# Moving dequantization and softmax scaling onto VectorE in a fused four-block kernel

## The chip, the core and the metric

The kernel runs on one core of a Trainium2 chip. Five engines work side by side, each through its own queue in order: TensorE (PE in the profile; its weight loads are PEld), VectorE (DVE), ScalarE (ACT), GpSimd (POOL) and SyncE (SP), which here issues most DMAs. They wait for each other by semaphores. The metric is the device time of one execution in microseconds; lower is better. Before the change the median of three runs is 1127.6 us (1125.81 to 1127.83).

## The reference, cut to what matters

Four residual blocks follow each other on x, 16 x 64 tokens of 512 channels (1024 tokens): a windowed attention, a routed LoRA layer, a rotary attention (32 query heads on 8 key-value heads, head size 128), and a gated feed-forward whose weights are packed in 4 bits. The change touches what is computed for the last two:

```python
# block 3, per batch of 64 tokens and per head
raw = einsum('bhqd,bhkd->bhqk', q, k) / scale
attn = softmax(raw + mask, axis=-1)
out = einsum('bhqk,bhkd->bhqd', attn, v)
x = x + tanh(g_xattn[1]) * (out @ wo)

# block 4, its three weight matrices
w = (qw[:, None, :] >> shifts[None, :, None] & MAXQ).reshape(-1, qweight.shape[1])
W = (w.astype(float32) - z[g_idx].astype(float32)) * scales[g_idx]
```

## The kernel before, in words

Each block is a stage of its own. The third, `rotary_attention`, runs over 4 pairs of key-value heads in 64 steps (`step(b, c)`). A step handles one tile: 128 tokens (two batches) and the four query heads of one key-value head. The steps are a software pipeline. In step n TensorE computes, in this order: the transpose of the probabilities of tile n-2 (`turn`), one projection (`project`), the output projection of tile n-3 (`project_out`, 12 matmuls of 512 columns, since fp32 products are split in three passes of high and low parts), the weighted values of tile n-2 (`weighted`), a second projection, and the scores of tile n+1. A projection is 12 matmuls of 512 columns too. Call j = n mod 4: steps with j = 0 and 1 have two projections of queries or keys, those with j = 2 one such and then one of the values, those with j = 3 none. The last seven steps have no projections.

Around that, per step:

- VectorE: `minimum` (scale, mask and row minimum of the scores), `rotary` (three multiplications by cosine and sine, once per projection of queries or keys), `add` (x plus the gated output projection of tile n-3), `low_out` (the low part `ol` of the weighted values; TensorE's `project_out` waits for it through `ol_ready`), the reciprocals of the row sums, and `unpack_weights` (shift and mask of a unit of the 4-bit weights).
- ScalarE: copies out of PSUM, four exponentials, the high part of a weight piece (`high_piece`) and of the weighted values, four scalings of the exponentials to probabilities, and the conversion of the unpacked integers to float.
- GpSimd: `rotary_sum` after each rotary (L1304, L1308), `low_piece` (L214: the low part of a weight piece, 512 columns for a key or value piece, 1024 columns for the others; steps with n mod 8 from 1 to 6 have one, in the order key, query, query, value, output, output), then subtraction of zeros, multiplication by scales (L885, L893), and the indirect DMA that gathers zeros and scales for the unit two steps on.
- SyncE: loads of weight pieces and packed weights, stores of the dequantized weights.

Dequantization is cut in 43 units, one in each of steps 1 to 43: 32 units of 128 x 344 and 11 of up to 128 x 512. The buffers of a unit are doubled. The order within a step is the order of the code; nothing else sets it. Lines in this section and in the rows below are those of the kernel before.

Of the kernel before, what the change touches and what calls it, by code (L numbers as in the profile page):

```python
# [25 lines left out]
P = 128  # L26
# [803 lines left out]
def unit_shape(u):  # L830

    if u < WIDE_UNITS:
        return P, QCOLS
    return inner(u - WIDE_UNITS), D
# [32 lines left out]
    dve.tensor_scalar(raw, raw, g["nib"][0:rows, 0:1], 15, ALU.logical_shift_right, ALU.bitwise_and).then_inc(g["qn_ready"], 1)  # L867


def weights_to_float(act, g, u):  # L870

    rows, cols = unit_shape(u)
    act.wait_ge(g["qn_ready"], u + 1)
    if u >= 2:
        act.wait_ge(g["w_stored"][u % 2], 16 * (u // 2))
    act.activation(g["dq"][0:rows, u % 2, 0:cols], g["qraw"][0:rows, u % 2, 0:cols], ACT.Copy).then_inc(g["q_used"], 1)


def subtract_zeros(pool, g, u):

    rows, cols = unit_shape(u)
    w = g["dq"][0:rows, u % 2, 0:cols]
    pool.wait_ge(g["q_used"], u + 1)
    pool.wait_ge(g["sz_landed"][u % 2], 16 * (u // 2 + 1))
    pool.tensor_tensor(w, w, g["sz"][0:rows, u % 2, cols:2 * cols], ALU.subtract).then_inc(g["zeros_out"], 1)  # L885


def multiply_scales(pool, g, u):

    rows, cols = unit_shape(u)  # L890
    w = g["dq"][0:rows, u % 2, 0:cols]
    pool.wait_ge(g["zeros_out"], u + 1)
    pool.tensor_tensor(w, w, g["sz"][0:rows, u % 2, 0:cols], ALU.mult).then_inc(g["w_ready"], 1)  # L893


def store_weights(sp, g, u):
# [247 lines left out]
def rotary_attention(nc, a, g):  # L1144
# [40 lines left out]
    with ExitStack() as ctx:  # L1185
# [19 lines left out]
        g["qraw"] = sb("qraw", [P, 2, D], I32)  # L1205
        g["sz"] = sb("sz", [P, 2, 2 * D])
        g["dq"] = sb("dq", [P, 2, D])
        for name in ("qn_ready", "q_used", "zeros_out", "w_ready"):
            g[name] = sem(name)
        for name in ("q_landed", "sz_landed"):  # L1210
            g[name] = [sem(f"{name}{i}") for i in range(2)]
# [81 lines left out]
        @block.gpsimd  # L1293
        def _(pool):
            def rotary_sum(b, sl, p):

                r = NROT * sl + p
                h = sl % NHALF
                pool.wait_ge(rope_a, SLOTS2 * NROT * b + r + 1)
                if sl >= 1:  # L1300

                    pool.wait_ge(sc_done, STEPS2 * b + max(TPH * (sl - 1), 1))
                if p == 0:
                    pool.tensor_tensor(kT[:, h * HALF:(h + 1) * HALF], ra[:, r % 2, :], rb[:, r % 2, :], ALU.add)\  # L1304
                        .then_inc(rope_ready, 1)
                else:
                    turn = lambda buf: buf[:, r % 2, :].rearrange("p (i b t) -> p i b t", i=TPH, b=BT)
                    pool.tensor_tensor(qT[:, h * TPH:(h + 1) * TPH, :, p - 1, :], turn(ra), turn(rb), ALU.add)\  # L1308
                        .then_inc(rope_ready, 1)

            def step(b, c, last=False):
                sl, j = c // TPH, c % TPH
                if projecting(c, last):
                    for p in ROTARY_OF[j]:
                        rotary_sum(b, sl + 1, p)
                due = piece_due(c, last)
                if due:
                    piece, db, odd = due
                    low_piece(pool, g, b + db, odd, piece)
                u = unit_at(step_number(b, c))  # L1320
                if u is not None:
                    subtract_zeros(pool, g, u)
                    multiply_scales(pool, g, u)
                    if u + 2 < Q_UNITS:
                        gather_scales(pool, g, u + 2)

            for p in range(NROT):
                rotary_sum(0, 0, p)
            low_piece(pool, g, 0, 0, O01)
            low_piece(pool, g, 0, 0, O23)  # L1330
            gather_scales(pool, g, 0)
            gather_scales(pool, g, 1)
            for c in range(HEAD):
                step(0, c)
            for b in range(PAIRS - 1):
                for c in BODY:
                    step(b, c)
            for c in BODY:
                step(PAIRS - 1, c, last=True)
            row_scales(pool, g, st)  # L1340

        @block.scalar
        def _(act):
# [36 lines left out]
                    act.activation(part, part, ACT.Exp, scale=-1.0, bias=mn[:, c % 2, u:u + 1],  # L1380
                                   accum_out=sm[:, c % 2, u:u + 1]).then_inc(exp_ready, 1)

            def probabilities(b, c):

                m = step_number(b, c)
                act.wait_ge(rs_ready, m + 1)
                if c >= 2:
                    act.wait_ge(aT_done, m - 1)
                for u in range(GROUPS):
                    last = act.activation(pr[:, c % 2, u * C:(u + 1) * C], s[:, c % 2, u * C:(u + 1) * C], ACT.Copy,  # L1390
                                          scale=rs[:, c % 2, u:u + 1])
                last.then_inc(pr_ready, 1)

            def turned(b, c):
                act.wait_ge(aT_done, step_number(b, c) + 1)
                if c >= 2:
# [9 lines left out]
            def step(b, c, last=False):  # L1406

                sl, j = c // TPH, c % TPH
                if tile_exists(c - 2, last):
                    turned(b, c - 2)  # L1410
                if tile_exists(c, last):
                    exps(b, c)
                due = piece_due(c, last)
                if due:
                    piece, db, odd = due
                    high_part(b + db, piece, odd)
                if tile_exists(c - 2, last):
                    high_out(b, c - 2)
                if projecting(c, last) and j == 2:
                    values_out(b, sl + 1)  # L1420
                if projecting(c, last) and j == 3:
                    values(b, sl + 1)
                if tile_exists(c, last):
                    probabilities(b, c)
                u = unit_at(step_number(b, c))
                if u is not None:
                    weights_to_float(act, g, u)

            for i in range(TPH):
                norm_high(act, g, n, XT, i)  # L1430
# [15 lines left out]
        def _(dve):  # L1446
# [28 lines left out]
                dve.tensor_reduce(mn[:, c % 2, :], s[:, c % 2, :].rearrange("p (u k) -> p u k", u=GROUPS), AX.X, ALU.min)\  # L1475
                   .then_inc(min_ready, 1)

            def one_over_sums(b, c):
                m = step_number(b, c)
                dve.wait_ge(exp_ready, GROUPS * (m + 1))  # L1480
                if c >= 2:
                    dve.wait_ge(pr_ready, m - 1)
                dve.reciprocal(rs[:, c % 2, :], sm[:, c % 2, :]).then_inc(rs_ready, 1)  # L1483

            def low_out(b, c):
                dve.wait_ge(oh_ready, step_number(b, c) + 1)
# [10 lines left out]

            def step(b, c, last=False):
                sl, j = c // TPH, c % TPH
                if tile_exists(c, last):  # L1500
                    minimum(b, c)
                u = unit_at(step_number(b, c))
                units = ROTARY_OF[j] if projecting(c, last) else ()
                for p in units[:1]:
                    rotary(b, sl + 1, p)
                if tile_exists(c - 3, last):
                    add(b, c - 3, last)
                if tile_exists(c - 2, last):
                    low_out(b, c - 2)
                if tile_exists(c, last):  # L1510
                    one_over_sums(b, c)
                for p in units[1:]:
                    rotary(b, sl + 1, p)
                if u is not None and u + 1 < Q_UNITS:
                    unpack_weights(dve, g, u + 1)
# [463 lines left out]
```

## Time and profile before

| | |
|---|---|
| median of 3 runs | 1127.6 us |
| profiled execution, its own time | 1127.6 us |
| span of its instructions | 1125.8 us |
| mean granted TensorE clock | 0.955 |
| PE / PEld busy | 1020.1 us (91%) / 734.5 us (65%) |
| DVE busy | 722.2 us (64%) |
| ACT busy | 426.7 us (38%) |
| POOL busy | 543.8 us (48%) |
| four scalings a step on ACT, L1390 | x256, 68.2 us busy |
| conversion on ACT, L876, from 385 to 900 us | 21.6 us busy in three shapes |
| subtraction and multiplication on POOL, L885 and L893, wide units | 30.1 and 29.7 us busy |

The span is the time from the first to the last instruction; the execution's own time has a little around it. Busy time says how full an engine is, not what the end waits for: that is read from the order of time. The rotary attention stage with its dequantization lies between about 350 and 927 us of the span. Before it come the windowed attention and the LoRA layer, after it the feed-forward.

### The profile page before, as it was taken

The page shows a single profiled execution, that of the slowest core. Times are in us where ns is not written, and L with a number is a line of the kernel's source. Part 1 is how long each engine was busy: PE and PEld are TensorE (multiplying, and loading weights), DVE is VectorE, ACT ScalarE, POOL GpSimd, SP SyncE. Part 2 cuts the span into 40 slices and gives each one's busy share as a digit, 9 for nine tenths or more (in the row PEclk, how much of TensorE's full clock was granted, in tenths as well). Part 3 has the DMA queues.
Part 4 walks back from the last instruction along what each step waited for, and adds up shares of the span by engine and source line. Part 5 has one row for each costly group of instructions (what it writes and reads, how often), then busy time and mean ns, then how long its engine had stood idle before and what let it go on. Part 6 is the DMA issues. An engine that isn't in the chain of part 4 may idle for free. (4 is left out here: it accounts for less than half of the span.)

```text
span 1125.8 us, 13687 instructions
## 1 busy us (share of the span) xinstructions
PE 1020.1 (91%) x4696; PEld 734.5 (65%) x4696; DVE 722.2 (64%) x1101; ACT 426.7 (38%) x1225; POOL 543.8 (48%) x382
## 2 busy tenths in 40 slices
PE   5688888788578999999999999999999977999998
PEld 1333333345356777777777777777777756888787
DVE  4899998858756777777777777765655544232223
ACT  3233332213212454655455545455354533222121
POOL 3466665545524675766657767763333103132121
PEclk9899998868788999999999999999999998999999
DMA  7000000000230333443333434431010006120001
GB/s 268 1 0 1 1 1 1 1 0 20 65 94 11 122 123 95 129 142 99 115 108 123 138 119 150 169 108 48 28 39 2 1 1 185 47 57 15 1 0 75
DMA packets 60965, 75.93 MB, mean 67 GB/s; under 512 B 8445, under 2 KB 44069, under 8 KB 60889
## 3 DMA queue, kind: packets, MB, share of 16 engines
q1 hardware_dynamic: 56032, 57.66, 16.1%
q0 software_dynamic: 4144, 17.04, 4.8%
q8 instruction: 38, 0.62, 0.2%
q10 hardware_dynamic: 720, 0.36, 0.1%
q14 instruction: 31, 0.25, 0.1%
HBM read 64.37 MB, written 10.68 MB: 67 GB/s over the span
## 5 line engine op out<-in xcount | busy, mean ns | idle before, releaser
L1308 POOL TENSOR_TENSOR shared<-shared 128x512 f32<-128x512 f32 x64 | 83.5, 1305 | 147.8 <-DVE shared L1461 147.1
L1380 ACT ACTIVATE c_xn<-c_xn,c_mn 128x64 f32<-128x64 f32 x256 | 85.9, 337 | 107.5 <-DVE c_mn L1475 107.5
L754 PE MATMUL ps<-woh,oh 128*128 128x512 f32 x256 | 103.7, 405 | 4.7 <-DVE ol L1487 4.7
L754 PE MATMUL ps<-xh,wqh 128*128 128x512 f32 x256 | 106.6, 416 | 0.4 <-DVE shared L1461 0.4
L372 POOL TENSOR_TENSOR r<-r 128x1024 f32<-128x1024 f32 x32 | 77.2, 2411 | 51.2 <-DVE r L540 51.1
L756 PE MATMUL ps<-woh,ol 128*128 128x512 f32 x256 | 101.3, 396 | 0.0
L755 PE MATMUL ps<-wol,oh 128*128 128x512 f32 x256 | 101.1, 395 | 0.0
L756 PE MATMUL ps<-xh,wql 128*128 128x512 f32 x256 | 100.5, 392 | 0.0
L755 PE MATMUL ps<-xl,wqh 128*128 128x512 f32 x256 | 99.9, 390 | 0.0
L1459 DVE TENSOR_TENSOR shared<-ps,cs 128x512 f32<-128x512 f32 x80 | 55.1, 689 | 68.9 <-PE ps L756 68.9
L540 DVE TENSOR_TENSOR r<-ps,vpad 128x512 f32<-128x512 f32 x128 | 79.3, 683 | 28.3 <-PE ps L629 28.3
L867 DVE TENSOR_SCALAR qraw<-qraw,nib 128x344 int32<-128x344 int32 (+2 forms) x43 | 78.9, 1835 | 10.9 <-DMA qraw<-in_gate_qweight 3.6
L1390 ACT ACTIVATE c_xn<-c_xn,c_rs 128x64 f32<-128x64 f32 x256 | 68.2, 338 | 38.5 <-DVE c_rs L1483 38.5
L1492 DVE SCALAR_TENSOR_TENSOR x<-ps,gate,x 128x512 f32<-128x512 f32 x64 | 48.0, 750 | 52.2 <-PE ps L756 51.6
L1592 PEld LDWEIGHTS ps<-shared 128*128 128x128 f32 x512 | 66.3, 193 | 10.1 <-issue 6.6
L1592 PE MATMUL ps<-shared 128*128 128x64 f32 x512 | 65.4, 271 | 4.8 <-POOL shared L1308 3.8
L754 PE MATMUL ps<-xh,wh 128*128 128x512 f32 (+1 forms) x176 | 68.7, 390 | 0.6 <-POOL wl L1741 0.6
L1487 DVE TENSOR_TENSOR ol<-ps,oh 128x512 fp32r<-128x512 f32 x64 | 44.1, 689 | 38.2 <-ACT oh L1404 38.2
L1741 POOL TENSOR_TENSOR wl<-wf,wh 128x512 fp32r<-128x512 f32 (+1 forms) x22 | 28.6, 1322 | 82.7 <-ACT wh L1751 82.7
L756 PE MATMUL ps<-xh,wl 128*128 128x512 f32 (+1 forms) x176 | 68.5, 389 | 0.0
L755 PE MATMUL ps<-xl,wh 128*128 128x512 f32 (+1 forms) x176 | 68.5, 389 | 0.0
L1404 ACT ACTIVATE oh<-ps 128x512 fp32r<-128x512 f32 x64 | 38.0, 594 | 74.3 <-PE ps L1617 74.3
(173 smaller groups left out, 2430.2 us busy)
## 6 DMA issues: line engine op xcount, KB each, us to landing
stage<-in_wq SPq DMA_DIRECT2D x16, 512.0 KB, 4.1
stage<-in_wo SPq DMA_DIRECT2D x16, 512.0 KB, 3.9
w_wide<-dq SPq DMA_DIRECT2D x32, 172.0 KB, 2.8
wf<-w_wide SPq DMA_DIRECT2D x20, 256.0 KB, 3.1
qraw<-in_gate_qweight SPq DMA_DIRECT2D x16, 172.0 KB
qraw<-in_up_qweight SPq DMA_DIRECT2D x16, 172.0 KB
qraw<-in_down_qweight SPq DMA_DIRECT2D x10, 256.0 KB
w_down<-dq SPq DMA_DIRECT2D x10, 256.0 KB, 2.7
```

Source lines behind the costliest of these rows:

```text
L372: pool.tensor_tensor(r2[:, 2 * m:2 * m + 2, :], r[:, w:w + 2, :], r[:, w + GW:w + GW + 2, :], ALU.add).then_inc(rsum_ready, 1)
L540: dve.tensor_tensor(r[:, w, :], RING[(2 + n) % 3], vpad[:, i % 3, w:w + D], ALU.mult)\
L754: pe.matmul(dst, lh, rh, start=(first and c == 0), stop=False)
L755: pe.matmul(dst, lh, rl, start=False, stop=False)
L756: last = pe.matmul(dst, ll, rh, start=False, stop=(final and c == chunks - 1))
L867: dve.tensor_scalar(raw, raw, g["nib"][0:rows, 0:1], 15, ALU.logical_shift_right, ALU.bitwise_and).then_inc(g["qn_ready"], 1)
L1308: pool.tensor_tensor(qT[:, h * TPH:(h + 1) * TPH, :, p - 1, :], turn(ra), turn(rb), ALU.add)\
L1380: act.activation(part, part, ACT.Exp, scale=-1.0, bias=mn[:, c % 2, u:u + 1], accum_out=sm[:, c % 2, u:u + 1]).then_inc(exp_ready, 1)
L1390: last = act.activation(pr[:, c % 2, u * C:(u + 1) * C], s[:, c % 2, u * C:(u + 1) * C], ACT.Copy, scale=rs[:, c % 2, u:u + 1])
L1459: dve.tensor_tensor(A, bank, cs[:, 0, :].unsqueeze(1).broadcast_to([P, nb, C]), ALU.mult)
L1492: dve.scalar_tensor_tensor(x[:, i, :], ps[:, WO[c % 2], :], gate[:, 1:2], x[:, i, :], ALU.mult, ALU.add)\
L1592: last = pe.matmul(dst[:, u * C:(u + 1) * C], qT[:, i, k, 2 * hp:2 * hp + 2, :].rearrange("p h t -> p (h t)"), kT[:, i * P + k * C:i * P + ...
```

## The change

Three things move, all in the rotary attention stage.

1. The dequantization arithmetic goes to VectorE. The conversion on ScalarE is gone: VectorE's subtraction reads the integers themselves and writes float. The multiplication by the scales is VectorE's as well. GpSimd keeps the gather.
2. The four scalings of a tile's exponentials on ScalarE become one multiplication on VectorE, with the four reciprocals broadcast over 64 columns each.
3. `low_out` of tile n-2, which stood in the middle of step n, becomes the first thing of step n+1. From the step on in which the last tiles run without projections it keeps its old place.

```diff
-    act.activation(g["dq"][0:rows, u % 2, 0:cols], g["qraw"][0:rows, u % 2, 0:cols], ACT.Copy).then_inc(g["q_used"], 1)
-def subtract_zeros(pool, g, u):
+def subtract_zeros(dve, g, u):
+    dve.wait_ge(g["qn_ready"], u + 1)
+    dve.wait_ge(g["sz_landed"][u % 2], 16 * (u // 2 + 1))
     if u >= 2:
+        dve.wait_ge(g["w_stored"][u % 2], 16 * (u // 2))
+    dve.tensor_tensor(g["dq"][0:rows, u % 2, 0:cols], g["qraw"][0:rows, u % 2, 0:cols], g["sz"][0:rows, u % 2, cols:2 * cols],
+                      ALU.subtract).then_inc(g["q_used"], 1)
-    pool.tensor_tensor(w, w, g["sz"][0:rows, u % 2, 0:cols], ALU.mult).then_inc(g["w_ready"], 1)
+    dve.wait_ge(g["q_used"], u + 1)
+    dve.tensor_tensor(w, w, g["sz"][0:rows, u % 2, 0:cols], ALU.mult).then_inc(g["w_ready"], 1)
...
@@ GpSimd, step
-                if u is not None:
-                    subtract_zeros(pool, g, u)
-                    multiply_scales(pool, g, u)
-                    if u + 2 < Q_UNITS:
-                        gather_scales(pool, g, u + 2)
+                if u is not None and u + 2 < Q_UNITS:
+                    gather_scales(pool, g, u + 2)
...
@@ VectorE
-            def one_over_sums(b, c):
+            def probabilities(b, c):
                 dve.wait_ge(exp_ready, GROUPS * (m + 1))
+                dve.reciprocal(rs[:, c % 2, :], sm[:, c % 2, :]).then_inc(rs_ready, 1)
+                dve.wait_ge(rs_ready, m + 1)
                 if c >= 2:
-                    dve.wait_ge(pr_ready, m - 1)
-                dve.reciprocal(rs[:, c % 2, :], sm[:, c % 2, :]).then_inc(rs_ready, 1)
+                    dve.wait_ge(aT_done, m - 1)
+                dve.tensor_tensor(pr[:, c % 2, :].rearrange("p (u k) -> p u k", u=GROUPS),
+                                  s[:, c % 2, :].rearrange("p (u k) -> p u k", u=GROUPS),
+                                  rs[:, c % 2, :].unsqueeze(2).broadcast_to([P, GROUPS, C]), ALU.mult).then_inc(pr_ready, 1)
...
@@ VectorE, step
+                early = last and c >= STEPS2 - TPH
+                if tile_exists(c - 3, last) and not (last and c > STEPS2 - TPH):
+                    low_out(b, c - 3)
                 if tile_exists(c, last):
                     minimum(b, c)
                 u = unit_at(step_number(b, c))
+                if u is not None:
+                    subtract_zeros(dve, g, u)
                 units = ROTARY_OF[j] if projecting(c, last) else ()
                 for p in units[:1]:
                     rotary(b, sl + 1, p)
                 if tile_exists(c - 3, last):
                     add(b, c - 3, last)
-                if tile_exists(c - 2, last):
+                if early and tile_exists(c - 2, last):
                     low_out(b, c - 2)
                 if tile_exists(c, last):
-                    one_over_sums(b, c)
+                    probabilities(b, c)
+                if u is not None:
+                    multiply_scales(dve, g, u)
                 for p in units[1:]:
                     rotary(b, sl + 1, p)
                 if u is not None and u + 1 < Q_UNITS:
                     unpack_weights(dve, g, u + 1)
```

VectorE's order in a step with j = 2 before: `minimum` (`c_xn`, `c_mn`), `rotary` (`shared`), `add` (`x`), `low_out` (`ol`), the reciprocal (`c_rs`), the unpacking (`qraw`). The next step begins with its own `minimum`:

```order
L1470 SCALAR_TENSOR_TENSOR c_xn<-ps,mask 128x256
L1475 TENSOR_REDUCE c_mn<-c_xn 128x4
L1459 TENSOR_TENSOR shared<-ps,cs 128x512
L1460 TENSOR_TENSOR shared<-ps,cs 64x512
L1461 TENSOR_TENSOR shared<-ps,cs 64x512
L1492 SCALAR_TENSOR_TENSOR x<-ps,gate,x 128x512
L1487 TENSOR_TENSOR ol<-ps,oh 128x2x4x64
L1483 RECIPROCAL c_rs<-c_sm 128x4
L867 TENSOR_SCALAR qraw<-qraw,nib 128x344
```

The same step in the changed kernel, from its `minimum` to the first instruction of the next step. `c_xn<-c_xn,c_rs` is the scaling of the probabilities, `dq` are the dequantized weights:

```order
L1444 SCALAR_TENSOR_TENSOR c_xn<-ps,mask 128x256
L1449 TENSOR_REDUCE c_mn<-c_xn 128x4
L877 TENSOR_TENSOR dq<-qraw,sz 128x344
L1433 TENSOR_TENSOR shared<-ps,cs 128x512
L1434 TENSOR_TENSOR shared<-ps,cs 64x512
L1435 TENSOR_TENSOR shared<-ps,cs 64x512
L1470 SCALAR_TENSOR_TENSOR x<-ps,gate,x 128x512
L1455 RECIPROCAL c_rs<-c_sm 128x4
L1459 TENSOR_TENSOR c_xn<-c_xn,c_rs 128x256
L886 TENSOR_TENSOR dq<-dq,sz 128x344
L867 TENSOR_SCALAR qraw<-qraw,nib 128x344
L1465 TENSOR_TENSOR ol<-ps,oh 128x2x4x64
```

Three instructions have come in, and `ol` has moved from behind `x` to behind the unpacking.

GpSimd before, two steps with j = 1 and j = 2 (`shared` are the rotary sums, `wol` the low pieces):

```order
L1308 TENSOR_TENSOR shared<-shared 128x8x64 x2
L214 TENSOR_TENSOR wol<-stage,woh 128x1024
L885 TENSOR_TENSOR dq<-dq,sz 128x344
L893 TENSOR_TENSOR dq<-dq,sz 128x344
L858 DMA sz<-table_wide,index 128x688
L1308 TENSOR_TENSOR shared<-shared 128x8x64
L214 TENSOR_TENSOR wol<-stage,woh 128x1024
L885 TENSOR_TENSOR dq<-dq,sz 128x344
```

And a step pair of the same kind in the changed kernel:

```order
L1301 TENSOR_TENSOR shared<-shared 128x8x64 x2
L214 TENSOR_TENSOR wol<-stage,woh 128x1024
L858 DMA sz<-table_wide,index 128x688
L1301 TENSOR_TENSOR shared<-shared 128x8x64
L214 TENSOR_TENSOR wol<-stage,woh 128x1024
L858 DMA sz<-table_wide,index 128x688
```

What is left of a step on GpSimd is its rotary sums, its low piece and, up to step 41, the gather.

## Rows read from the trace of the kernel before

**Rows 1.** Stretches: from:to, length, busy us of PE, PEld, DVE, ACT, POOL (x instructions); then granted clock.

```profile
355.00:360.00 5.00, 1.74 (x8) 1.12 (x6) 3.60 (x6) 0.00 (x0) 2.33 (x2) 0.94 0.00 0
360.00:365.00 5.00, 4.44 (x15) 3.89 (x16) 0.84 (x2) 1.43 (x8) 5.00 (x3) 0.50 0.18 52
365.00:370.00 5.00, 5.00 (x23) 4.10 (x21) 2.36 (x5) 0.51 (x3) 2.94 (x4) 0.87 0.68 224
...
385.00:900.00 515.00, 513.73 (x2586) 402.45 (x2585) 354.11 (x545) 262.38 (x935) 301.53 (x236) 1.00 0.30 97
```

**Rows 2.** Groups of instructions by line and shape: busy us, mean ns, idle before.

```profile
L522 DVE TENSOR_TENSOR att<-att,rs 128x1024 f32<-128x1024 f32 x8 | 9.8, 1224 | 0.3
```

**Rows 3.** Order of time (start us, us, engine, line), POOL and DVE at 1063.

```profile
1062.85 1.30 POOL L1830 TENSOR_TENSOR wdl<-wd,wdh 128x512 fp32r<-128x512 f32 x1 [19.49 <-ACT wdh L1823]
...
1063.76 1.47 DVE L1837 TENSOR_TENSOR hl<-h,hh 128x1024 fp32r<-128x1024 f32 x1 [1.91 <-ACT hh L1824]
```

**Rows 4.** Order of time on DVE, steps 25 and 26.

```profile
590.67 0.69 DVE L1461 TENSOR_TENSOR shared<-ps,cs 64x512 f32<-64x512 f32 x1
591.39 0.40 DVE L867 TENSOR_SCALAR qraw<-qraw,nib 128x344 int32<-128x344 int32 x1
...
592.15 0.42 DVE L1475 TENSOR_REDUCE c_mn<-c_xn 128x4 f32<-128x256 f32 x1
...
595.89 0.75 DVE L1492 SCALAR_TENSOR_TENSOR x<-ps,gate,x 128x512 f32<-128x512 f32 x1 [0.71 <-PE ps L756]
597.16 0.69 DVE L1487 TENSOR_TENSOR ol<-ps,oh 128x512 fp32r<-128x512 f32 x1 [0.52 <-ACT oh L1404]
```

**Rows 5.** Order of time on POOL, steps 25 and 26.

```profile
591.44 1.50 POOL L1308 TENSOR_TENSOR shared<-shared 128x512 f32<-128x512 f32 x1 [4.39 <-DVE shared L1461]
592.89 1.32 POOL L214 TENSOR_TENSOR wkvl<-stage,wkvh 128x512 fp32r<-128x512 f32 x1
...
597.38 1.30 POOL L1308 TENSOR_TENSOR shared<-shared 128x512 f32<-128x512 f32 x1
598.63 2.40 POOL L214 TENSOR_TENSOR wql<-stage,wqh 128x1024 fp32r<-128x1024 f32 x1
```

**Rows 6.** Order of time on DVE and POOL, steps 21 and 22.

```profile
555.62 1.53 DVE L867 TENSOR_SCALAR qraw<-qraw,nib 128x344 int32<-128x344 int32 x1
...
556.90 2.55 POOL L214 TENSOR_TENSOR wol<-stage,woh 128x1024 fp32r<-128x1024 f32 x1
...
562.63 1.29 POOL L1308 TENSOR_TENSOR shared<-shared 128x512 f32<-128x512 f32 x1
...
562.93 4.43 DVE L867 TENSOR_SCALAR qraw<-qraw,nib 128x344 int32<-128x344 int32 x1 [0.76 <-DMA qraw<-in_up_qweight]
...
563.87 2.40 POOL L214 TENSOR_TENSOR wol<-stage,woh 128x1024 fp32r<-128x1024 f32 x1
```

**Rows 7.** Order of time on PE: first matmul of the output projection, six steps.

```profile
384.48 0.47 PE L754 MATMUL ps<-woh,oh 128*128 128x512 f32 x1
...
557.11 0.39 PE L754 MATMUL ps<-woh,oh 128*128 128x512 f32 x1
...
564.50 0.48 PE L754 MATMUL ps<-woh,oh 128*128 128x512 f32 x1
...
592.88 0.39 PE L754 MATMUL ps<-woh,oh 128*128 128x512 f32 x1
...
600.27 0.48 PE L754 MATMUL ps<-woh,oh 128*128 128x512 f32 x1
...
608.21 0.39 PE L754 MATMUL ps<-woh,oh 128*128 128x512 f32 x1
```

**Rows 8.** All instructions of line 867: ns min/median/max, first and last start.

```profile
L867 DVE TENSOR_SCALAR qraw<-qraw,nib x43: 369/1532/4999, 358.9 to 742.4; 128x344 int32<-128x344 int32 x32, 128x512 int32<-128x512 int32 x10, 96x512 int32<-96x512 int32 x1
```

**Rows 9.** Order of time on DVE and POOL, step 1.

```profile
378.40 1.52 DVE L867 TENSOR_SCALAR qraw<-qraw,nib 128x344 int32<-128x344 int32 x1
...
379.68 1.39 POOL L214 TENSOR_TENSOR wkvl<-stage,wkvh 128x512 fp32r<-128x512 f32 x1
```

More of the change, by code:

```diff
@@ L867, in unpack_weights, with multiply_scales @@
     dve.tensor_scalar(raw, raw, g["nib"][0:rows, 0:1], 15, ALU.logical_shift_right, ALU.bitwise_and).then_inc(g["qn_ready"], 1)
-def weights_to_float(act, g, u):
+def subtract_zeros(dve, g, u):
     rows, cols = unit_shape(u)
-    act.wait_ge(g["qn_ready"], u + 1)
+    dve.wait_ge(g["qn_ready"], u + 1)
+    dve.wait_ge(g["sz_landed"][u % 2], 16 * (u // 2 + 1))
     if u >= 2:
-        act.wait_ge(g["w_stored"][u % 2], 16 * (u // 2))
-    act.activation(g["dq"][0:rows, u % 2, 0:cols], g["qraw"][0:rows, u % 2, 0:cols], ACT.Copy).then_inc(g["q_used"], 1)
-def subtract_zeros(pool, g, u):
+        dve.wait_ge(g["w_stored"][u % 2], 16 * (u // 2))
+    dve.tensor_tensor(g["dq"][0:rows, u % 2, 0:cols], g["qraw"][0:rows, u % 2, 0:cols], g["sz"][0:rows, u % 2, cols:2 * cols],
+                      ALU.subtract).then_inc(g["q_used"], 1)
+def multiply_scales(dve, g, u):
     rows, cols = unit_shape(u)
     w = g["dq"][0:rows, u % 2, 0:cols]
[L883 to L892, printed above, removed]
-    pool.tensor_tensor(w, w, g["sz"][0:rows, u % 2, 0:cols], ALU.mult).then_inc(g["w_ready"], 1)
+    dve.wait_ge(g["q_used"], u + 1)
+    dve.tensor_tensor(w, w, g["sz"][0:rows, u % 2, 0:cols], ALU.mult).then_inc(g["w_ready"], 1)
 def store_weights(sp, g, u):
@@ L1207, in rotary_attention @@
         g["dq"] = sb("dq", [P, 2, D])
-        for name in ("qn_ready", "q_used", "zeros_out", "w_ready"):
+        for name in ("qn_ready", "q_used", "w_ready"):
             g[name] = sem(name)
@@ L1381, in exps @@
                                    accum_out=sm[:, c % 2, u:u + 1]).then_inc(exp_ready, 1)
[L1383 to L1392, printed above, removed]
             def turned(b, c):
@@ L1422, in step @@
                     values(b, sl + 1)
[L1423 to L1427, printed above, removed]
             for i in range(TPH):
```

## The prediction

> **What bounds the kernel now.** I read the busy time by stretch first, then the order of time on the engines that the change touches. In the attention stretch from 385 to 900 us TensorE is busy 513.73 of 515.00 us at a granted clock of 1.00 [rows 1]: it idles 1.3 us in all. So no engine beside TensorE can give back more than 1.3 us there. All added and moved work lies in this stretch and the 20 us ahead of it. ScalarE and GpSimd, which are relieved, are hidden work. What remains to ask is whether VectorE, which gets that work, still delivers in time. What TensorE asks of it is `ol`, which it needs before each output projection (`project_out`).
>
> Call the steps n = 0 to 63 and j = n mod 4. Before, `ol` of tile n-2 was made in step n, a whole step ahead of its use in step n+1. Now it is VectorE's first instruction of step n+1, behind everything that step n leaves on VectorE. So the slack, once a step, is now what lies between VectorE's queue and the first output-projection matmul of the next step.
>
> **Removed.** Per step ScalarE loses four scaling ACTIVATEs and one conversion, and, in 43 steps, GpSimd loses two operations. TensorE waits for neither beyond the 1.3 us, so I price their removal at 0, with that as the ceiling. GpSimd does get to its next operation earlier. On the DMA queues nothing is added: SyncE's load of unit u+2 is released by VectorE's subtraction, early in the step, and its store and GpSimd's gather by VectorE's multiplication; what they bring is used two steps on, and two steps are 15 us (564.50 from 557.11 is one, 600.27 from 592.88 too [rows 7]): 0. If the gather came late, the subtraction would wait for it and everything below shift by that.
>
> **Added on VectorE.** In each of 43 steps one subtraction and one multiplication (32 of 344 columns, 11 of 512), in each of 64 steps one 256-column multiplication. All read two operands from SBUF. The trace has this form only at 1024 columns, 1.224 us [rows 2]; with the 256-column reduction at 0.42 us [rows 4] the slope is 0.804/768 = 1.05 ns a column, so 0.42, 0.51 and 0.69 us for 256, 344 and 512 (the last is what the 512-column `ol` takes [rows 4]). Neighbours without a wait overlap by 0.08 us, so they cost 0.43 in a row for 344. By number that is 64 x 0.42 + 64 x 0.51 + 22 x 0.69 = 75 us more of VectorE, which was busy 354 of the 515 us [rows 1]: its queue is not full, and this alone stalls nobody.
>
> **What they wait for.** The hl subtraction, also two SBUF operands, was issued at 1063.76 while GpSimd's operation ran until 1062.85 + 1.30 = 1064.15. It ended at 1065.23, so 1.08 us after GpSimd did, though it was 0.39 us into its time: it stood still until GpSimd was done, and then needed 1.05 ns a column [rows 3]. The unpacking `tensor_scalar` does the same: 0.40 us when it comes first, 1.53 behind one GpSimd operation, 4.43 behind several in a row (issued at 562.93, done at 567.36, after those that started at 562.63 and 563.87) [rows 4 to 6]. So after GpSimd ends I charge 0.27 (256), 0.36 (344), 0.53 us (512). The Trainium skill, SBUF — State Buffer, "Who interferes with whom", states it as a rule: a VectorE instruction with two SBUF inputs contends with a GpSimd instruction that reads SBUF, and the pair is held for a whole instruction. The trace agrees in the 1.08 us. The page lets whichever starts first go first; the 4.43 us instruction was passed by the 2.40 us operation of 563.87, which started after it, so there the measurement decides. By strict first-come the sum below moves by under 0.1 us a step, because the second VectorE operation then waits for the GpSimd operation that the first got ahead of; with no contention at all it would be that of the second rival.
>
> **Step j = 2 into j = 3, the light case.** Steps 25 to 27 [rows 4, 5, 7]. Rotary of step 25 ends 591.36; unpacking ends 591.79; `ol` is next (0.69, less 0.08): 592.40, in time for the projection at 592.88. Minimum pair: 593.2. Subtraction: GpSimd's low piece runs until 592.89 + 1.32 = 594.21, plus 0.36 = 594.57. Three rotary operations of 0.69 with 0.02 between them, started 0.08 early: 596.6. Their end releases GpSimd's rotary sum (0.08 later, 1.30), to 598.0, and the low piece of this step (2.40, back to back, started 0.05 early) runs to 600.3. x's add (0.75) and the reciprocal lie beside that. The scaling multiplication of the probabilities is issued inside the sum and waits to the end of the low piece, +0.27; or it slips in between and the scales multiplication waits instead. Then 0.43 multiplication, 0.32 unpacking, 0.61 `ol`, 0.06 to TensorE: 1.69 us after GpSimd, 602.0. TensorE wants it at 600.27. Stall 1.7 us.
>
> **The heavy case.** Where the low piece of the j = 1 step is the 1024-column one, steps 21 to 23 [rows 6, 7]: the unpacking loses to GpSimd (ends 557.15), `ol` reaches TensorE at 557.82 against 557.11, stall 0.7. Low piece until 559.45, subtraction 559.81, rotary 561.9, sum and low piece 565.6, plus 1.69 = 567.25 against 564.50: together 2.75 us.
>
> **The other transitions.** j = 0 into 1 has the 0.7 us stall when the unpacking loses. Its median of 1532 ns is a lost contest [rows 8], so I take three in four: 0.53 us. Of j = 3 into 0: the output projection now starts at 602.0, x's add 3.0 us later (595.89 behind 592.88), then the reciprocal, to 605.9; if a 2.40 us low piece starts just then, plus 1.69, `ol` comes at 610.0, and TensorE needs it at 608.21 + 1.7 = 609.9: I count 0. Steps 44 on have neither subtraction nor unpacking: 0. The last seven steps keep `ol` in its old place and GpSimd idles there: 0.
>
> **Sum.** The j = 2 transition occurs with dequantization at n = 2, 6 ... 42. Six light (2, 10 ... 42) x 1.7 = 10.2; five heavy (6, 14 ... 38) x 2.75 = 13.8; ten at j = 0 (4, 8 ... 40) x 0.53 = 5.3; the three transitions with 512-column units add 0.17 + 0.17 + 0.09 each, 1.3. Step 2 is worse: it has no output projection of its own, so TensorE arrives 2.8 us earlier. Unpacking ends 379.92, low piece 381.07, subtraction 381.4, rotary 383.5, sum and low piece 387.2, `ol` 388.9, TensorE wants 384.48 [rows 7, 9]: 4.4 instead of 1.7, +2.7. Total 33.3 us. The clock adds to it: from 355 to 360 us TensorE was busy 1.74 of 5.00, and the granted clock was 0.50 in the five us after and 0.87 in the next five [rows 1]. At the lower level of 1.2 GHz half of the time is lost: 2.5 + 0.65, with the 0.06 x 5 lost just before, 3.4 us. I charge this once, for step 2. 33.3 + 3.4 = 36.7. The profiled execution took 1127.6 us (span 1125.8), which is also the median, so the forecast is 1164 us. Bounds of the parts: 0 for all stalls if VectorE always goes first; 2.75 + 0.7 at every one of the 11 transitions gives 38 + 6 = 44.
>
> **Rivals.**
> 1. *Not slower.* GpSimd, not VectorE, gives way: VectorE's new operations go through at once. From 596.6 the add (0.67), the reciprocal (0.17) and 0.42 + 0.43 + 0.32 + 0.61 + 0.06 give 599.3, under the 600.27, and every stall goes. It decides at the probabilities of the j = 2 step: it holds if they are done by 598.8. Price 0, gain at most 1.3: 1126.5 to 1128. For: at 591.39 the unpacking did go first and GpSimd's 1.30 became 1.50 [rows 4, 5]. Against: that one was issued ahead of GpSimd's start, and this one cannot be.
> 2. *The new forms don't wait for GpSimd, only the unpacking does.* Light transitions: 599.5 + 0.2 + 0.67 = 600.3, 0 us. Heavy: the low piece ends at 564.8, `ol` at 565.7, 1.2 us in all. 5 x 1.2 + 5 + step 2 at 3.4 + 3.4 of clock = 18: 1146. Against it stands the 1.08 us.
> 3. *The clock.* The 1.7 to 2.75 us stalls also lower it. 3.4 us for each of five heavy ones: +17, 1181; for all ten others +34, 1198. For: the halt of [rows 1] was followed by the lower level. Against: it was longer; no row here shows what follows one of 2 us.
>
> **Chances.** Forecast 0.56 with its own range 1150 to 1176 (stalls of 1 to 3.5 us at 11 places); rival 1 0.08; rival 2 0.14; rival 3 0.18; something else, 0.04. Within 0.2% (2.3 us, about what a measurement of this kernel can tell from no change) I put three quarters of rival 1; faster by more takes a gain that the stretch does not hold: same 0.06, faster 0.03, slower 0.91. The range, 1140 to 1188, takes in rival 2, the forecast and the lower half of rival 3.
>
> **What would show it.** Right: in the changed profile TensorE's waits name VectorE's `ol` with 25 to 40 us in 385 to 940, the longest 4 us near step 2, in a pattern of one long wait every 36 us up to step 42 and none after; VectorE's two SBUF-operand forms have means well over 0.42 and 0.51 us, most at the j = 2 step; ScalarE's and GpSimd's busy time lower by about 90 us each, to no gain. Wrong: a mean near 0.42 and 0.51 (rival 2), `ol` waits of a few us in all (rival 1), granted clock below 0.97 over the stretch (rival 3), or long waits of TensorE for `masked` or the rotary sums, which I count as 0.

## The result, and the profile after

The changed kernel takes 1170.4 us (median of 4 runs, 1168.65 to 1170.88) against 1127.3 us of the kernel before beside it. The ratio is 1.038, with a 95% interval of 1.036 to 1.040: slower by 43 us. The forecast was 1164 us, slower by 36.7, in a range of 1140 to 1188.

From the page of the changed kernel: its span, the busy time of each engine, the granted TensorE clock in 40 slices, and the group of TensorE's instructions that start an output projection (busy, mean ns, idle before it and who ended most of it).

```profile
span 1169.7 us, 13349 instructions
PE 1037.1 (89%) x4696; PEld 741.4 (63%) x4696; DVE 796.0 (68%) x1251; ACT 349.8 (30%) x926; POOL 457.7 (39%) x296
PEclk8899998869888899999999999999999998999999
L754 PE MATMUL ps<-woh,oh 128*128 128x512 f32 x256 | 108.8, 425 | 32.9 <-DVE ol L1465 28.1
```

ScalarE is relieved by 76.9 us and GpSimd by 86.1, VectorE has 73.8 more, and TensorE, whose work has not changed, is busy 17.0 us longer, in part because it ran at the lower clock (19.3 us of its busy time from 385 to 900 us lie at the lower level, none before, and half of that is extra). The last line names the new wait: 28.1 us of idle TensorE ended by `ol`. In the kernel before such waits are 4.7 us, nearly all of it in the last steps (us in total, times, longest, from 360 to 960 us):

```profile
PE ps L754 <- DVE ol L1487: 4.7, 6, 1.5
```

In that kernel TensorE idled 1.3 us in the whole stretch from 385 to 900 us [rows 1]. The same stretch now (length; busy of PE, PEld, DVE, ACT, POOL; granted clock):

```profile
385.00:900.00 515.00, 487.13 (x2382) 375.80 (x2382) 398.60 (x643) 178.19 (x601) 212.33 (x148) 0.98 0.31 99
```

There are 28 us of idle time in it, and VectorE, which all wait for, has 116 us of its own left. So a full queue can't be the reason; that it is the place in the queue is what the experiments test.

One transition from a j = 2 to a j = 3 step, the heavy case, in the order of time (start us, us, engine, line). It is the transition from step 22 to 23, the one of [rows 6]:

```profile
583.49 0.75 DVE L1470 SCALAR_TENSOR_TENSOR x<-ps,gate,x 128x512 f32<-128x512 f32 x1
583.54 1.30 POOL L1301 TENSOR_TENSOR shared<-shared 128x512 f32<-128x512 f32 x1 [1.25 <-DVE shared L1435]
584.16 0.17 DVE L1455 RECIPROCAL c_rs<-c_sm 128x4 f32<-128x4 f32 x1
584.36 0.76 DVE L1459 TENSOR_TENSOR c_xn<-c_xn,c_rs 128x256 f32<-128x256 f32 x1
584.79 2.59 POOL L214 TENSOR_TENSOR wol<-stage,woh 128x1024 fp32r<-128x1024 f32 x1
585.04 2.71 DVE L886 TENSOR_TENSOR dq<-dq,sz 128x344 f32<-128x344 f32 x1
587.67 0.39 DVE L867 TENSOR_SCALAR qraw<-qraw,nib 128x344 int32<-128x344 int32 x1
587.98 0.68 DVE L1465 TENSOR_TENSOR ol<-ps,oh 128x512 fp32r<-128x512 f32 x1
...
588.71 0.52 PE L754 MATMUL ps<-woh,oh 128*128 128x512 f32 x1 [1.52 <-DVE ol L1465]
```

The scaling of the probabilities (L1459) was issued inside GpSimd's rotary sum, waited for its end at 584.84, and got through between that sum and the low piece: 0.76 us instead of the 0.42 it needs alone. The low piece (L214) came next, and the scales multiplication (L886), ready at 585.04, stood until it ended at 587.38: 2.71 us for 0.50 us of work. `ol` sat two instructions behind it, and TensorE idled 1.52 us. This is the chain that the forecast computed, with the second of its two ways in which the scaling and the multiplication can share the wait.

To see the whole loss I take, for each step, how much later its first output-projection matmul starts than in the kernel before, and add up the increases (us), from the two traces:

| up to step 3 | j = 0 into 1 (ten) | j = 1 into 2 (ten) | j = 2 into 3 (ten) | j = 3 into 0 (ten) | step 44 on | sum |
|---|---|---|---|---|---|---|
| 7.4 | 4.2 | 7.8 | 16.3 | 7.2 | 0.6 | 43.5 |

Of the 7.4 at the first, 1.0 lies ahead of the stage, where nothing was changed. A heavy pair (j = 1 into 2, then 2 into 3) costs 0.79 + 1.87 = 2.66 us, a light one 0.69 + 1.12 = 1.81. The column j = 3 into 0 is time at the lower clock: no new wait lies in it, and it is net of two short waits of the kernel before (0.70 and 0.30 us for `c_xn`) that are gone.

### The profile page after: what moved, and what is told of

The parts are those of the page before. It is cut to its first block and busy times, and to the rows that moved or that the text cites. A ratio compares the mean times of both kernels' runs of the same rounds, so it can differ in the third digit from the quotient of the medians.

```text
span 1169.7 us, 13349 instructions
## 1 busy us (share of the span) xinstructions
PE 1037.1 (89%) x4696; PEld 741.4 (63%) x4696; DVE 796.0 (68%) x1251; ACT 349.8 (30%) x926; POOL 457.7 (39%) x296
## 5 line engine op out<-in xcount | busy, mean ns | idle before, releaser
L754 PE MATMUL ps<-woh,oh 128*128 128x512 f32 x256 | 108.8, 425 | 32.9 <-DVE ol L1465 28.1
L756 PE MATMUL ps<-woh,ol 128*128 128x512 f32 x256 | 104.7, 409 | 0.0
L755 PE MATMUL ps<-wol,oh 128*128 128x512 f32 x256 | 104.3, 408 | 0.0
L754 PEld LDWEIGHTS ps<-woh,oh 128*128 128x128 f32 x256 | 50.1, 196 | 54.1 <-DVE ol L1465 31.8
L629 PE MATMUL ps<-turned,spread 128*128 128x512 f32 x128 | 54.2, 506 | 7.4 <-DVE r L540 5.9
L754 PEld LDWEIGHTS ps<-xh,wqh 128*128 128x128 f32 x256 | 48.1, 188 | 18.2 <-issue 8.6
```

The lines of the kernel that those rows point to most:

```text
L629: pe.matmul(RING[(2 + n) % 3], spread[:, w % GW, :], turned[:, w // GW, :], start=True, stop=True)\
L754: pe.matmul(dst, lh, rh, start=(first and c == 0), stop=False)
L755: pe.matmul(dst, lh, rl, start=False, stop=False)
L756: last = pe.matmul(dst, ll, rh, start=False, stop=(final and c == chunks - 1))
```

## The experiments

Each is compared with the kernel before on the same chip (1127.0 to 1127.7 us). The parts are named as in the section on the change: 1 the dequantization, 2 the scaling, 3 the move of `low_out`. The theory is that part 3 does the harm, by putting `ol` behind VectorE instructions that GpSimd makes stand; its main rival is that the added VectorE work does it.

**All but the move.** The changed kernel, with `low_out` back at its old place.

```diff
-                early = last and c >= STEPS2 - TPH
-                if tile_exists(c - 3, last) and not (last and c > STEPS2 - TPH):
-                    low_out(b, c - 3)
...
-                if early and tile_exists(c - 2, last):
+                if tile_exists(c - 2, last):
                     low_out(b, c - 2)
```

> The changed kernel with `low_out` of tile n-2 back in the middle of step n, the new work still on VectorE. Theory A (the loss is the place of `ol` behind VectorE's tail, which GpSimd lengthens): TensorE waits for nothing new, all 42 us come back, 1126 to 1131 us, although VectorE does the same 75 us more. Rival B (VectorE has too much to do in a step, wherever `ol` stands): at least half of the loss stays, above 1148 us. TensorE's waits for `ol` in the attention stretch: under 2 us by A, over 12 by B.

Measured: 1128.3 us over 10 runs, ratio 1.001 (1.000 to 1.002). Its stretch of [rows 1], and TensorE's waits for `ol` (us in total, times, longest):

```profile
385.00:900.00 515.00, 513.52 (x2587) 402.55 (x2586) 417.39 (x690) 188.51 (x655) 218.85 (x153) 1.00 0.31 99
...
PE ps L754 <- DVE ol L1465: 5.5, 7, 1.5
```

TensorE is busy 513.52 us at a full clock, as before, and VectorE carries 417 us instead of 354. Of the waits one (0.85 us) is at step 3 and the others are in the last steps, which had them before. All the added arithmetic, stalls and all, is hidden as soon as `ol` is made early: over the whole kernel VectorE is busy 67 us longer (789.5 against 722.2), and that costs 0.6 us here, by the interval 2.3 at most.

**The move alone.** The kernel before, with part 3 only.

```diff
+                early = last and c >= STEPS2 - TPH
+                if tile_exists(c - 3, last) and not (last and c > STEPS2 - TPH):
+                    low_out(b, c - 3)
                 if tile_exists(c, last):
...
-                if tile_exists(c - 2, last):
+                if early and tile_exists(c - 2, last):
                     low_out(b, c - 2)
```

> The kernel before with nothing but `low_out` moved to the start of the next step; dequantization and scaling stay on ScalarE and GpSimd. Theory A: the unpacking at the end of the j = 2 step, which stood still 2.5 us (light) and 4.4 us (heavy) in the kernel before, now stands ahead of `ol`: 1.6 and 3.5 us of stall there, 0.7 at the other transitions, some 5 us around step 3, and up to 8 of clock: 1155 to 1175 us, so most of the loss without any of the new VectorE work. Rival B: the new work is the cause, and this kernel is within 8 us of the kernel before.

Measured: 1170.6 us, ratio 1.038 (1.036 to 1.040), so moving one 0.69 us instruction a step costs the whole 43 us. The place of the fence above, in this kernel:

```profile
582.23 1.29 POOL L1308 TENSOR_TENSOR shared<-shared 128x512 f32<-128x512 f32 x1
582.47 3.58 DVE L867 TENSOR_SCALAR qraw<-qraw,nib 128x344 int32<-128x344 int32 x1 [1.09 <-DMA qraw<-in_up_qweight]
583.48 2.38 POOL L214 TENSOR_TENSOR wol<-stage,woh 128x1024 fp32r<-128x1024 f32 x1
585.98 0.68 DVE L1487 TENSOR_TENSOR ol<-ps,oh 128x512 fp32r<-128x512 f32 x1
586.71 0.50 PE L754 MATMUL ps<-woh,oh 128*128 128x512 f32 x1 [1.53 <-DVE ol L1487]
```

The total is that of the whole change, its make-up is not: counted from the start of the stage it loses 5.1 us up to step 3 instead of 6.5, then 7.0 in j = 0 into 1 instead of 4.2, and in j = 2 into 3 18.8 instead of 16.3. None of the new instructions is in these rows. The unpacking, which stood 4.43 us in the kernel before at no cost [rows 6], now stands 3.58 us in front of `ol`. The rows show one more condition: the unpacking began 1.09 us late, because its packed weights had not landed. Without that wait it would have started at 581.38, ahead of the rotary sum of 582.23. So in this kernel the late load is part of how the heavy stall comes about; in the changed kernel VectorE waits for such a load once, 0.54 us.

**Two parts at a time.** First the changed kernel with the scalings back on ScalarE (parts 1 and 3), cut to the calls:

```diff
@@ ScalarE, step
+                if tile_exists(c, last):
+                    probabilities(b, c)
@@ VectorE, step
-                    probabilities(b, c)
+                    one_over_sums(b, c)
```

> The changed kernel with the four scalings back on ScalarE; dequantization on VectorE and `low_out` moved. By the measured cost of each transition in the changed kernel, one operation less ahead of `ol` (0.35 us of the j = 2 tail) takes 0.4 to 1 us from each j = 2 to 3 transition, and without the probabilities blocked in steps 0 to 2 the stall at step 3 falls from 6 to some 4 us: 1158 to 1166 us. A rival, that the scaling is the operation whose wait for GpSimd makes the stall: under 1150, because the j = 2 stall goes.

Measured: 1163.5 us, ratio 1.032 (1.030 to 1.034). Heavy transitions j = 2 into 3 cost 1.5 us instead of 1.87, light ones 0.72 instead of 1.12: with the scaling out of the way the pile behind GpSimd is 0.4 us shorter. Step 3 costs 5.0 us from the start of the stage instead of 6.5, less of a gain than expected. Then parts 2 and 3, with the dequantization left on ScalarE and GpSimd, cut in the same way:

```diff
@@ ScalarE, step
-                if tile_exists(c, last):
-                    probabilities(b, c)
@@ VectorE, step
+                if tile_exists(c - 3, last) and not (last and c > STEPS2 - TPH):
+                    low_out(b, c - 3)
...
-                if tile_exists(c - 2, last):
+                if early and tile_exists(c - 2, last):
                     low_out(b, c - 2)
                 if tile_exists(c, last):
-                    one_over_sums(b, c)
+                    probabilities(b, c)
```

> The kernel before with `low_out` moved and the scaling of the probabilities on VectorE; dequantization stays where it was. Theory A: TensorE still stalls at every j = 2 to 3 transition, because GpSimd's sums, low pieces and dequantization operations are passed one after the other: 1150 to 1170. If dequantization on VectorE is the costly part (rival B1): under 1140.

Measured: 1183.5 us (1177.52 to 1189.53), ratio 1.048 (1.044 to 1.052), 13 us above the upper end of what I had expected. Its runs spread over 12 us, and the trace is that of the longest, 1189.5 us. A heavy transition in it:

```profile
590.31 1.30 POOL L1308 TENSOR_TENSOR shared<-shared 128x512 f32<-128x512 f32 x1
590.85 4.14 DVE L867 TENSOR_SCALAR qraw<-qraw,nib 128x344 int32<-128x344 int32 x1 [0.94 <-DMA qraw<-in_up_qweight]
591.56 2.37 POOL L214 TENSOR_TENSOR wol<-stage,woh 128x1024 fp32r<-128x1024 f32 x1
593.90 0.90 POOL L885 TENSOR_TENSOR dq<-dq,sz 128x344 f32<-128x344 f32 x1
594.87 0.91 POOL L893 TENSOR_TENSOR dq<-dq,sz 128x344 f32<-128x344 f32 x1
594.92 0.68 DVE L1478 TENSOR_TENSOR ol<-ps,oh 128x512 fp32r<-128x512 f32 x1
595.65 0.79 PE L754 MATMUL ps<-woh,oh 128*128 128x512 f32 x1 [2.41 <-DVE ol L1478]
```

Here the unpacking is first late by its own load (0.94 us; without it, it would have started at 589.91, ahead of the sum of 590.31), and then it stands behind three GpSimd operations that start one right after another, the third of them the dequantization subtraction (L885) that GpSimd still has. The heavy transition takes 2.74 us and the last three take 3.0 to 4.25, and more is lost to the lower clock: 11.7 us in the j = 3 steps instead of 7.2.

With the move in place, part 1 thus *saves*: some 13 us beside part 2 (1170.4 against 1183.5, with the spread just named) and 7 us without it (1163.5 against 1170.6; in the traces 5.0 of it lie in j = 2 into 3 and 2.9 in the lower clock). That sign I had not foreseen. GpSimd's shorter queue is one reason that the rows show, the load that comes late beside VectorE's queue another; no run separates the two. Part 2 costs 13 or 7 us on top of the move. Without the move parts 1 and 2 together cost 0.6 us.

**The low piece taken away.** The changed kernel, with GpSimd's low pieces cut to a column for each of their parts from step 8 on; the rest of the low parts is left out.

```diff
+    if small:
+        pool.tensor_tensor(piece_view(g, odd, piece, "l")[:, :, 0:1], stage_view(g, piece)[:, :, 0:1],
+                           piece_view(g, odd, piece, "h")[:, :, 0:1].bitcast(F32), ALU.subtract).then_inc(g["low_ready"], 1)
+        return
...
-                    low_piece(pool, g, b + db, odd, piece)
+                    low_piece(pool, g, b + db, odd, piece, small=step_number(b, c) >= 8)
```

> The changed kernel in which GpSimd's low pieces from step 8 on cover one column in place of 512 or 1024 (the rest of the low parts of the attention weights is left out); VectorE's instructions and their order are unchanged. Theory A, contention with GpSimd: the stalls of the j = 2 to 3 transitions from step 11 on vanish (14.4 us in the changed kernel's trace) and with them the lower clock behind them (5.6 us); the 0.7 us stalls of the other transitions, which come from the rotary sum, stay: 1148 to 1153 us. Rival B, VectorE's own load: nothing changes, 1168 to 1171.

Measured: 1151.2 us, ratio 1.021 (1.019 to 1.022). The same place:

```profile
577.67 0.38 POOL L215 TENSOR_TENSOR wol<-stage,woh 128x2 fp32r<-128x2 f32 x1
577.92 0.50 DVE L890 TENSOR_TENSOR dq<-dq,sz 128x344 f32<-128x344 f32 x1
578.35 0.39 DVE L871 TENSOR_SCALAR qraw<-qraw,nib 128x344 int32<-128x344 int32 x1
578.66 0.68 DVE L1469 TENSOR_TENSOR ol<-ps,oh 128x512 fp32r<-128x512 f32 x1
...
580.67 0.48 PE L758 MATMUL ps<-woh,oh 128*128 128x512 f32 x1
```

The multiplication takes 0.50 us instead of 2.71, `ol` is done at 579.34, and TensorE comes to it 1.3 us later without a wait. Of the j = 2 into 3 losses 3.0 of 16.3 us are left, 1.9 of these from step 7, which lies ahead of the edit; the clock's share falls from 7.2 to 1.1. What stays are 15.2 us of j = 0 into 1 and 1 into 2, where it is the rotary sum that holds the unpacking (12.0 in the changed kernel; here all ten contests of j = 0 into 1 were lost, there six), and step 3, also ahead of the edit, with 6.6 us from the start of the stage.

**The unpacking moved.** The changed kernel, with the unpacking of the next unit behind the next step's `ol` and `minimum`.

```diff
                 if u is not None:
+                    if u >= 1:
+                        unpack_weights(dve, g, u)
                     subtract_zeros(dve, g, u)
...
-                if u is not None and u + 1 < Q_UNITS:
-                    unpack_weights(dve, g, u + 1)
```

> The changed kernel with the unpacking of a unit behind the next step's `ol` and minimum, ahead of the subtraction, instead of ahead of `ol`. Theory A: the 0.7 us stalls of j = 0 to 1 vanish (4 us in sum). Those of j = 1 to 2 vanish too, but the chain through the low piece, subtraction, rotary, sum and next low piece is as long as before, so the j = 2 to 3 stall grows by as much: light 1.4 to 1.8, heavy 2.4 to 2.8 us. 1163 to 1169 us. Rival, stalls add up one by one: 12 us of 0.7 us stalls go and nothing grows, 1155 to 1160.

Measured: 1157.5 us, ratio 1.027 (1.026 to 1.029). The 0.7 us losses of j = 0 into 1 and 1 into 2 are gone: there the rotary is now followed by `ol` directly, without the unpacking between them. But j = 2 into 3 rises from 16.3 to 21.3 us (light 1.48, heavy 2.5), since the unpacking is now held at the head of the step and everything behind it slides:

```profile
571.96 2.42 POOL L214 TENSOR_TENSOR wol<-stage,woh 128x1024 fp32r<-128x1024 f32 x1
572.05 2.54 DVE L867 TENSOR_SCALAR qraw<-qraw,nib 128x344 int32<-128x344 int32 x1
574.62 0.52 DVE L877 TENSOR_TENSOR dq<-qraw,sz 128x344 f32<-128x344 int32 x1
...
578.47 2.56 POOL L214 TENSOR_TENSOR wol<-stage,woh 128x1024 fp32r<-128x1024 f32 x1
578.72 2.68 DVE L886 TENSOR_TENSOR dq<-dq,sz 128x344 f32<-128x344 f32 x1
```

The sizes of single transitions are those that the theory of the two engines gives, but the total lies 5.5 us below its range, where I had placed the rival. The rival is refuted all the same, since by it nothing would have grown. The two traces say where the rest went: the transitions give -12.1 and +5.0 us, the clock's share falls from 7.2 to 2.8, which I had not put in, and 1.9 us of the difference lie ahead of the stage.

**The changed kernel once more,** unchanged, for a second trace.

> The changed kernel once more, unchanged, for its trace. In the first trace the granted clock fell behind four of the five heavy j = 2 to 3 stalls (not behind that of step 7), and 5.6 us were lost to it. If it is the stall that lowers it, the stalls of steps 15, 23, 31 and 39 are followed by the lower level again, within 2 us of the same loss; if it is chance, other steps are, or none. The stalls themselves repeat: 1.9 us heavy, 1.1 us light, 0.7 us at the others, within 0.05 us.

Measured: 1168.8 us. The stalls of j = 2 into 3 repeat within 0.05 us, place by place, and so does step 3 from the start of the stage (6.5 us). Two things do not. The unpacking of j = 0 loses to GpSimd ten times of ten instead of six (7.0 us instead of 4.2), and where it newly loses, the next stall is 0.8 us instead of 0.69. And the lower clock follows one heavy stall, that of step 23, instead of four (2.8 us in the j = 3 steps instead of 7.2). The expectation that the same four would be followed by it again is not met.

**The halt before the stage.** The kernel before shows one idle time of TensorE that the change does not touch: 3.82 us up to 360.56, followed by the five microseconds at clock 0.50 of [rows 1]. Step 0's first projection needs nothing of what is waited for there, so the kernel before is given it ahead of the first scores:

```diff
@@ TensorE
             pe.wait_ge(n["xl_ready"], NT)
+            project(0, 1, 0)
             scores(0, 0)
...
                 for p in units[:1]:
-                    project(b, sl + 1, p)
+                    if (b, c) != (0, 0):
+                        project(b, sl + 1, p)
```

> The kernel before with TensorE's first projection of step 0 ahead of the first scores, where TensorE stood still for 3.8 us waiting for the rotary sum and then ran at the lower clock. The projection can start once the last rotary has freed its bank, 2.1 us into the halt. If the granted clock stays up: 4 to 5 us less, 1122 to 1124. If it falls all the same behind the shorter halt: 1124 to 1127. Rival, the halt is hidden by a later wait of the next steps (VectorE's minimum then comes 2.3 us later): no change, 1127.

Measured: 1124.9 us over 10 runs, ratio 0.998 (0.997 to 0.999): 2.1 us faster than the kernel before by the medians, 2.4 in the traces, and the fastest of all here. The first two of the stretches of [rows 1] in this kernel:

```profile
355.00:360.00 5.00, 2.77 (x12) 1.95 (x11) 3.86 (x7) 0.00 (x0) 2.06 (x2) 0.97 0.00 0
360.00:365.00 5.00, 5.00 (x21) 4.13 (x20) 0.31 (x1) 0.00 (x0) 5.00 (x3) 0.69 0.14 38
```

The halt shrinks to 2.23 us and the stay at the lower clock from 6.8 to 3.4 us. Worked out, that is 1.6 + 1.7 = 3.3 us, of which 2.4 arrive at the end. The same edit on top of the kernel with all but the move:

> The changed kernel with `low_out` in its old place and the filled head of the other kernel of this set. Additive: what the filled head gives on the kernel before, here too, from 1128: the same gain within 1 us. If it is less, the first steps are held by VectorE, which has the scaling and dequantization there.

Measured: 1127.7 us over 11 runs, ratio 1.0005 (0.9996 to 1.0014). There the edit is worth 0.6 us, not 2.4, and that difference is inside what the runs can tell. In the first steps of this trace TensorE waits for VectorE again: 0.61 and 0.36 us for `shared`, 0.83 for `ol`, of which the kernel with the filled head alone has none.

## Why the forecast came out as it did

**What bounds it, and where it breaks: held.** TensorE's slack is 1.3 us, the relief of ScalarE and GpSimd brings nothing, and what the change costs is read at `ol`. In the signs that the forecast named, TensorE's waits for `ol` from 385 to 940 us are 23.5 us, with 4.8 more before the same matmul that the trace puts down to no engine, against 25 to 40; the longest is 6.1 us, not 4. The move alone (1.038) and all but the move (1.001) show it from both sides. Of the DMA queues, priced at 0, the gather is 0: it follows 0.64 us behind the multiplication and nothing waits for it. The load of the packed weights is not quite: VectorE waited 0.54 us for one, ahead of step 3's `ol`.

**VectorE's new forms: held.** The subtraction of 344 columns takes 505 ns at best and the multiplication 502, the scaling of 256 columns 424, as worked out from [rows 2] and [rows 4]. Their means are far over that, from the groups of the changed kernel (busy, mean ns, idle before):

```profile
L1459 DVE TENSOR_TENSOR c_xn<-c_xn,c_rs 128x256 f32<-128x256 f32 x64 | 53.9, 843 | 2.2
L886 DVE TENSOR_TENSOR dq<-dq,sz 128x344 f32<-128x344 f32 x32 | 31.7, 991 | 0.0
L877 DVE TENSOR_TENSOR dq<-qraw,sz 128x344 f32<-128x344 int32 x32 | 20.6, 645 | 0.0
L867 DVE TENSOR_SCALAR qraw<-qraw,nib 128x344 int32<-128x344 int32 x32 | 25.0, 782 | 1.1 <-DMA qraw<-in_gate_qweight 0.5
```

The second rival, by which only the unpacking waits for GpSimd, falls with the 843 and 991 ns. The mean of the unpacking at 344 columns has fallen from 1735 ns to 782 (956 in the second trace): the scaling and the multiplication ahead of it now do a part of its waiting. VectorE stood still in the kernel before as well; now it does so in front of something that is needed.

**The two kinds of j = 2 transition: held in the sum, missed in the split of the light one.** Light pairs cost 1.81 us against 1.7, heavy ones 2.66 against 2.75, the ten together 24.1 against 23.6, wide units included. The light case was worked out with the unpacking winning in the j = 1 step, which would give 0 there. It lost every time (0.69 us each), and the stall at j = 2 was 1.12 instead of 1.7. With TensorE already 0.7 us late, `ol` at j = 2 is waited for that much less, so the sum of the pair came out although its split was wrong.

**j = 0 into 1: held in size, not in number.** 4.2 us against 5.3. A lost contest costs 0.58 to 0.78 us; it was lost six times of ten in one execution and ten times in the other, where three in four was charged.

**The stall before step 3's output projection: missed.** 6.5 us (7.4 less the 1.0 from ahead of the stage) against 4.4. VectorE in the changed kernel there:

```profile
377.85 1.40 DVE L1459 TENSOR_TENSOR c_xn<-c_xn,c_rs 128x256 f32<-128x256 f32 x1
...
384.96 0.68 DVE L1435 TENSOR_TENSOR shared<-ps,cs 64x512 f32<-64x512 f32 x1
385.67 0.18 DVE L1455 RECIPROCAL c_rs<-c_sm 128x4 f32<-128x4 f32 x1
385.88 3.91 DVE L1459 TENSOR_TENSOR c_xn<-c_xn,c_rs 128x256 f32<-128x256 f32 x1
389.72 0.50 DVE L886 TENSOR_TENSOR dq<-dq,sz 128x344 f32<-128x344 f32 x1
390.76 0.40 DVE L867 TENSOR_SCALAR qraw<-qraw,nib 128x344 int32<-128x344 int32 x1 [0.54 <-DMA qraw<-in_gate_qweight]
391.08 0.68 DVE L1465 TENSOR_TENSOR ol<-ps,oh 128x512 fp32r<-128x512 f32 x1
```

The forecast took step 2's rotary to end at 383.5; it ended at 385.64, 1.1 us late beyond the 1.0 that this execution is behind already. The working had counted the unpacking and the subtraction ahead of it but not the new scaling, which is in every step. In step 1 it took 1.40 us, 1.0 more than alone, ahead of that step's second rotary, and as much in step 0. The load of the packed weights came late and added 0.54 us, the rest is small change behind the low piece. Step 2 was worked out as a place of its own with only part of its new queue.

**The clock: missed by 3.8 us.** It was charged once, after step 2, with 3.4 us; the steps have 7.2. Behind the halt before step 3's output projection TensorE worked 6.0 us at the lower level. That is 3.0 us lost, of which 1.7 arrive, and the kernel before had a wait of 0.70 us there that is gone. But four of the five heavy stalls were followed by a lower stretch as well, for 5.5 us more. Right behind the heavy stall of the fence above (from 588.71 on):

```profile
585.00:589.00 4.00, 2.48 (x16) 2.04 (x16) 3.99 (x5) 0.98 (x2) 3.34 (x2) 1.00 0.19 64
589.00:593.00 4.00, 4.00 (x12) 3.02 (x11) 0.84 (x2) 1.43 (x8) 0.00 (x0) 0.57 0.87 299
```

TensorE is busy 4.00 of 4.00 us, at a granted 0.57. That is the third rival, at half its price: 1.56 us behind each of three stalls and 0.9 net behind the fourth, not 3.4, because the lower level (1.2 GHz instead of 2.4) lasted 3.4 us and takes half of that. In the second trace it came once. So the forecast's mechanism and a part of this rival were true together. Against the 36.7 forecast the trace has 42.5 us (43.5 less the 1.0 ahead of the stage); the 5.8 between them are the clock +3.8, step 3 +2.1, j = 0 into 1 -1.1, the ten pairs +0.5, step 60 +0.5.

**The rest.** Steps 44 to 59 cost nothing, as charged; step 60 costs 0.55, not charged. It is the last to take its `ol` from the new place, and step 59's scaling stands directly ahead of it: the 0.55 us are in every trace that has both the move and the scaling on VectorE, and 0.07 in the two that have the move without it. ScalarE lost 76.9 us, not 90: its instructions overlap their neighbours, so the busy time of a group is more than what the engine loses with it; that reading is an inference. GpSimd lost 86.1, against 90.

## What to carry to other kernels

When work is moved to an engine with room, look first at what stands in the queue ahead of the one result that the bounding engine waits for. Here 67 us more of VectorE's time were all but free and the place of a 0.69 us instruction cost 43 us. An instruction on a critical hand-over belongs ahead of everything that another engine can hold, above all ahead of VectorE operations that compete with GpSimd; the long duration of such an operation in a profile, harmless where it stands, is a warning for whatever gets put behind it.

## What the runs showed of the hardware

- A VectorE instruction can be passed by a GpSimd operation that starts after it. In the changed kernel the scaling recorded from 385.88 stood 3.91 us, behind the sum of 385.94 and the low piece of 387.15, and was done 0.29 us after the latter. The unpacking of 590.85 (move and scaling) stood 4.14 us behind three in a row. At 584.36 the scaling slipped in between two; and the unpacking of 591.39 went through ahead of a sum that started 0.05 us after it [rows 4, 5].
- The Trainium skill, SBUF — State Buffer, "Who interferes with whom", says that issue order decides who blocks. The traces agree where GpSimd is clearly ahead, as the sum of 583.54 is of the scaling of 584.36. For the GpSimd operation that comes next, and for leads of 0.05 us, they show either outcome.
- The outcome of a close contest is not fixed: six or ten of ten, in two executions of one program. The stalls of j = 2 into 3 repeat to 0.05 us.
- A subtraction that reads integers and floats and writes floats costs what the float one costs: 505 ns against 502 at 344 columns. The conversion on ScalarE was not needed.
- The granted clock fell to 0.50 for 3.4 us behind TensorE stalls of 1.5 us in some cases and not in others of the same length and in the same place of the program (four of five and one of five, in two executions); a 3.82 us halt came with 6.8 us of it and a 6.08 us halt with 10.2, both counted from within the halt. What decides it behind the short ones stays open.
